# Feed-forward inputs of batches 1 to 7: 16-bit halves split token-major and turned by DMA instead of by TensorE

**Profiler page.** The page is one execution under the profiler, slowest core; times in us unless marked ns, Lnnn a source line. Parts: engine busy times, 40 slices in busy tenths (PEclk is TensorE's granted clock), DMA queues, the critical chain, the costliest instruction groups (busy, mean ns, idle before and its releaser), DMA issues.

```text
span 1719.0 us, 39037 instructions
## 1 busy us (share of the span) xinstructions
PE 1570.1 (91%) x14272; PEld 769.6 (45%) x14272; DVE 1310.6 (76%) x2004; ACT 906.4 (53%) x1585; POOL 1115.4 (65%) x1099
## 2 busy tenths in 40 slices
PE   2789899999999999999999998878999999999997
PEld 1245445445445445444445444433444444444443
DVE  6769869968968969868977976747777777777774
ACT  2664454364354445445545444327666666666662
POOL 0348638828838838828846856958777767777773
PEclk9899999999999999999999998989999999999999
DMA  7031151152142042134124029220110111111101
GB/s 236 5 102 31 28 136 36 30 114 57 25 110 63 21 103 67 28 71 102 26 62 113 21 56 251 46 66 15 36 56 32 60 53 32 54 49 38 38 25 62
DMA packets 214765, 109.80 MB, mean 64 GB/s; under 512 B 133877, under 2 KB 185777, under 8 KB 214577
## 3 DMA queue, kind: packets, MB, share of 16 engines
q1 hardware_dynamic: 214576, 107.37, 23.5%
HBM read 80.57 MB, written 26.76 MB: 62 GB/s over the span
## 4 chain that ended last, share of the span: by engine, by line
PE 64%; DVE 11%; issue 9%; POOL 8%; ACT 5%; DMA 1%; SPq 0%; DVEq 0%; POOLq 0%; ACTq 0%
PE ps_in L781 16%; PE ps_in L941 8%; PE ps_yo L956 7%; PE ps_yd L956 7%; PE ps_in L803 6%; PE ps_s L941 4%; PE ps_t L941 4%; DVE pre L1293 3%; POOL xend L1688 3%; PE ps_yd L855 2%; PE ps_d L843 2%; PE ps_yo L867 2%; PE ps_t L828 2%; PE ps_s L880 2%; POOL y L1708 1%
## 5 line engine op out<-in xcount | busy, mean ns | idle before, releaser
L1089 ACT ACTIVATE decay<-ps_d 128x512 f32<-128x512 f32 x256 | 149.2, 592 | 242.5 <-PE ps_d L843 167.7
L781 PE MATMUL ps_in<-u_hi,w_hi 128*128 128x512 f16 x576 | 222.7, 387 | 33.4 <-DVE pre L1293 16.2
L1688 POOL TENSOR_TENSOR xend<-xpad,decay 128x256 f32<-128x256 f32 x256 | 207.8, 832 | 64.5 <-PE ps_yo L880 44.3
L803 PE MATMUL ps_in<-w_out,zg 128*128 128x512 f32 x512 | 233.0, 609 | 0.9
L781 PE MATMUL ps_in<-u_lo,w_hi 128*128 128x512 f16 x576 | 221.6, 385 | 0.0
L781 PE MATMUL ps_in<-u_hi,w_lo 128*128 128x512 f16 x576 | 221.6, 385 | 0.0
L1794 POOL TENSOR_TENSOR gate_sum<-gate_sum,gate_part 128x512 f32<-128x512 f32 x88 | 142.1, 1615 | 102.8 <-DVE gate_part L1609 102.4
L1381 DVE TENSOR_TENSOR mix<-decay,gb 128x1024 f32<-128x1024 f32 x128 | 194.0, 1516 | 16.9 <-ACT decay L1089 15.9
L1293 DVE SCALAR_TENSOR_TENSOR pre<-ps_in,cws,pre 128x511 f32<-128x511 f32 (+2 forms) x240 | 179.0, 746 | 28.5 <-ACT pre L1029 22.8
L803 PEld LDWEIGHTS ps_in<-w_out,zg 128*128 128x128 f32 x512 | 96.6, 194 | 133.9 <-issue 133.9
L1029 ACT ACTIVATE pre<-ps_in,cb,cws 128x512 f32<-128x512 f32 x80 | 62.3, 779 | 151.0 <-PE ps_in L781 151.0
(11 more groups left out here) (192 smaller groups left out, 3711.7 us busy)
## 6 DMA issues: line engine op xcount, KB each, us to landing
ebc<-e_dram SPq DMA_DIRECT2D x256, 64.0 KB, 2.8
u<-u_t SPq DMA_DIRECT2D x9, 1024.0 KB, 5.8
res<-u_tok SPq DMA_DIRECT2D x32, 256.0 KB, 3.3
x_dram<-res SPq DMA_DIRECT2D x32, 256.0 KB, 2.3
xa<-x_dram SPq DMA_DIRECT2D x8, 1024.0 KB, 5.9
xr<-x_dram SPq DMA_DIRECT2D x32, 256.0 KB, 2.6
out<-xr SPq DMA_DIRECT2D x32, 256.0 KB, 2.0
fw_words<-gu_words SPq DMA_DIRECT2D x32, 176.0 KB, 3.7
```

Of the source, the lines that this page charges most:

```text
L781: last = mm(ps_in[bk][:, :], w[:, k, col:col + P], u[:, k, :], start=(k == 0 and j == 0), stop=(k == KT - 1 and j == 2))
L803: last = mm(ps_in[bk][:, :], zg[:, k, tt * P:(tt + 1) * P], w_out[:, k, :], start=(k == 0), stop=(k == CT - 1))
L1089: ac(decay[:, n % NG, :, :].rearrange("p a b -> p (a b)"), ps_d[n % 2][:, :], ACT.Exp).then_inc(e_done, 1)
L1688: g_.tensor_tensor(xend[:, pairs, :], xpad[:, c % 2, pairs, :], decay[:, g, :, CH - 1:CH].broadcast_to([P, CT, 2 * HD]), ALU.mult).then_in ...
```

**Timings so far.**

| | value |
|---|---|
| time, median of three | 1717.51 us (1714.26 to 1717.83) |
| span of the profiled execution | 1719.0 us |
| PE busy | 1570.1 us, 91% of the span |
| DVE busy | 1310.6 us, 76% |
| ACT busy | 906.4 us, 53% |
| POOL busy | 1115.4 us, 65% |
| DMA queue q1 | 107.37 MB, 23.5% of 16 engines |
| chain that ended last | PE 64%, DVE 11%, issue 9%, POOL 8%, ACT 5% |

**Computes.**

```python
x = _layernorm(x + _L0_attn_ref(x, ...))     # x: (8, 512, 512) float32
x = _layernorm(x + _L0_ffn_ref(x, ...))

def _L0_ffn_ref(x, gate_up_packed, gate_up_scales, down_packed, down_scales):
    w_gu = _dequant_fp4(gate_up_packed, gate_up_scales, 128)    # (2 * 1408, 512)
    w_down = _dequant_fp4(down_packed, down_scales, 128)        # (512, 1408)
    gate_up = jnp.einsum('bsh,oh->bso', x, w_gu)
    gate, up = (gate_up[..., :1408], gate_up[..., 1408:])
    h = silu(gate) * up
    y = jnp.einsum('bsi,hi->bsh', h, w_down)
    rms = jnp.sqrt(jnp.mean(y * y, axis=-1, keepdims=True) + 1e-6)
    return y / rms
```

**Modification.** For batch 0 nothing changes. For batches 1 to 7 ScalarE and VectorE now make the two 16-bit halves directly from `xa`, token-major, into two new buffers `xh16` and `xl16`, one piece for each 128 tokens, at units 12, 18, 24 and 30 (plus 2 for ScalarE and 5 for VectorE). SyncE issues a DMA transpose of a 128x512 16-bit piece into `xt_hi` or `xt_lo` as soon as that piece is there: eight for each batch. TensorE makes no transposes for these batches, and its next period waits for the eight DMAs. In SyncE's order the eight stand behind the load of the second `xr` tile and ahead of the period's stores. The next `xa` is loaded once the halves have been made.

```diff
--- before.py
+++ after.py
@@ -345,6 +345,8 @@
         xt_lo1 = sb2("xt_lo1", [P, KT, L], F16)
         h_hi1 = sb2("h_hi1", [P, FT, L], F16)
         h_lo1 = sb2("h_lo1", [P, FT, L], F16)
+        xh16 = sb2("xh16", [P, TT, DM], F16)
+        xl16 = sb2("xl16", [P, TT, DM], F16)
         p2.close()
 
         xt_hi, xt_lo, h_hi, h_lo = (xt_hi0, xt_hi1), (xt_lo0, xt_lo1), (h_hi0, h_hi1), (h_lo0, h_lo1)
@@ -427,6 +429,9 @@
         tr_full = sem("tr_full")
         xh_done = sem("xh_done")
         xl_done = sem("xl_done")
+        half_hi = sem("half_hi")
+        half_lo = sem("half_lo")
+        xt_in = sem("xt_in")
         gs_in = sem("gs_in")
         gs_done = sem("gs_done")
         gu_full = sem("gu_full")
@@ -458,7 +463,8 @@
 
 
 
-        TURN_AT = [12 + TILE_UNITS * i for i in range(KT)]
+        TURN_AT = [12 + 6 * t for t in range(TT)]
+        XT_IN = 16 * 2 * TT
         TILE_MMS = 3 * FT
         assert UNITS % TT == 0 and 2 * TILE_MMS == 3 * TILE_UNITS
 
@@ -636,7 +642,12 @@
                     sp.dma_start((dn_hi, dn_lo)[part][:, :, cols], dn_dram[part][:, :, cols]).then_inc(gw_in, 16)
 
             def load_xa(f):
-                need(sp, tr_full, f * KT)
+                if isinstance(f, int) and f <= 1:
+                    need(sp, tr_full, f * KT)
+                else:
+                    sp.wait_ge(half_hi, (f - 1) * TT)
+                    settled(sp)
+                    sp.wait_ge(half_lo, (f - 1) * TT)
                 settled(sp)
                 sp.dma_start(xa[:, :, :], x1_dram[bass.ds(f * L, L), :].rearrange("(t p) n -> p t n", p=P)).then_inc(xa_in, 16)
 
@@ -721,6 +732,17 @@
             for tt in range(TT):
                 sp.wait_ge(x1_out[tt], nb * 16)
 
+            def turn(f, par):
+                need(sp, gu_full, (f - 1) * UNITS)
+                settled(sp)
+                for t in range(TT):
+                    sp.wait_ge(half_hi, (f - 1) * TT + t + 1)
+                    settled(sp)
+                    sp.dma_start_transpose(xt_hi[par][:, :, t * P:(t + 1) * P], xh16[:, t, :]).then_inc(xt_in, 16)
+                    sp.wait_ge(half_lo, (f - 1) * TT + t + 1)
+                    settled(sp)
+                    sp.dma_start_transpose(xt_lo[par][:, :, t * P:(t + 1) * P], xl16[:, t, :]).then_inc(xt_in, 16)
+
             def load_xr(f, tt):
                 need(sp, out_out[tt % 2], f * 32 + 16 * (tt // 2))
                 settled(sp)
@@ -740,6 +762,8 @@
                     store_out(p.d - 1, TT - 1)
                 if p.down:
                     load_xr(p.d, 1)
+                if p.next:
+                    turn(p.f + 1, 1 - p.par)
                 if p.down:
                     for tt in range(TT - 1):
                         store_out(p.d, tt)
@@ -880,11 +904,11 @@
                     mm(to[:, :].rearrange("p (q d) -> p q d", d=HD), gb[rows, c % 2, CH:CH + NS], xend[rows, :, h2 * HD:(h2 + 1) * HD],
                        start=True, stop=True).then_inc(s_full, 1)
 
-            def turn(f, tiles):
-
-                pe.wait_ge(xa_in, 16 * (f + 1))
+            def turn(tiles):
+
+                pe.wait_ge(xa_in, 16)
                 for i in tiles:
-                    need(pe, xl_done, f * KT + i - 1)
+                    need(pe, xl_done, i - 1)
                     for t in range(TT):
                         last = tr(ps_t2[i % 2][:, t * P:(t + 1) * P], xa[:, t, i * P:(i + 1) * P], ident[:, :])
                     last.then_inc(tr_full, 1)
@@ -911,7 +935,7 @@
                 if st.kind == "last":
 
                     pe.wait_ge(e_done, nb * SLOTS)
-                    turn(0, range(KT))
+                    turn(range(KT))
                 for name in st.tail:
                     if name[0] == "a":
                         aux(st.proj, 0, int(name[1]))
@@ -960,16 +984,17 @@
 
             def ffn(p):
                 if p.gate:
-                    pe.wait_ge(xh_done, (p.f + 1) * KT)
-                    pe.wait_ge(xl_done, (p.f + 1) * KT)
+                    if p.first:
+                        pe.wait_ge(xh_done, KT)
+                        pe.wait_ge(xl_done, KT)
+                    else:
+                        pe.wait_ge(xt_in, p.f * XT_IN)
                 for u in range(UNITS):
                     if p.gate:
                         gate_up(p, u)
                     if p.down:
                         for at in range(3 * u // 2, 3 * (u + 1) // 2):
                             down(p, at)
-                    if p.next and u in TURN_AT:
-                        turn(p.f + 1, [TURN_AT.index(u)])
 
 
             end = Stage("last", nb - 1)
@@ -1108,17 +1133,20 @@
                         ln_dt(st.proj)
                 tail(st)
 
-            def turn(f, par, tiles):
+            def turn(tiles):
                 for i in tiles:
-                    act.wait_ge(tr_full, f * KT + i + 1)
-                    if i == 0:
-                        need(act, gu_full, (f - 1) * UNITS)
-                    ac(xt_hi[par][:, i, :], ps_t2[i % 2][:, :], ACT.Copy, scale=1024.0).then_inc(xh_done, 1)
+                    act.wait_ge(tr_full, i + 1)
+                    ac(xt_hi0[:, i, :], ps_t2[i % 2][:, :], ACT.Copy, scale=1024.0).then_inc(xh_done, 1)
+
+            def high_half(f, t):
+                act.wait_ge(xa_in, 16 * (f + 1))
+                need(act, xt_in, (f - 1) * XT_IN)
+                ac(xh16[:, t, :], xa[:, t, :], ACT.Copy, scale=1024.0).then_inc(half_hi, 1)
 
             def tail(st):
                 if st.kind == "last":
                     act.wait_ge(dt_dve, nb * DT_STEPS)
-                    turn(0, 0, range(KT))
+                    turn(range(KT))
                     square(st.scan, NC - 1)
                 order = list(st.tail)
                 if "z3" in order:
@@ -1243,7 +1271,7 @@
                     for d, tt in p.tiles(u, 0):
                         squares(d, tt)
                     if p.next and u - 2 in TURN_AT:
-                        turn(p.f + 1, 1 - p.par, [TURN_AT.index(u - 2)])
+                        high_half(p.f + 1, TURN_AT.index(u - 2))
 
             act.wait_ge(gs_done, 1)
             periods(act, ffn)
@@ -1463,11 +1491,17 @@
                             take_out(st, TT - 1)
                             norm_tile(st, TT - 1)
 
-            def turn(f, par, tiles):
+            def turn(tiles):
                 for i in tiles:
-                    dve.wait_ge(xh_done, f * KT + i + 1)
-                    v.scalar_tensor_tensor(xt_lo[par][:, i, :], ps_t2[i % 2][:, :], 1024.0, xt_hi[par][:, i, :],
+                    dve.wait_ge(xh_done, i + 1)
+                    v.scalar_tensor_tensor(xt_lo0[:, i, :], ps_t2[i % 2][:, :], 1024.0, xt_hi0[:, i, :],
                                            ALU.mult, ALU.subtract).then_inc(xl_done, 1)
+
+            def low_half(f, t):
+                dve.wait_ge(half_hi, (f - 1) * TT + t + 1)
+                need(dve, xt_in, (f - 1) * XT_IN)
+                v.scalar_tensor_tensor(xl16[:, t, :], xa[:, t, :], 1024.0, xh16[:, t, :],
+                                       ALU.mult, ALU.subtract).then_inc(half_lo, 1)
 
             def body(st):
                 b = st.scan
@@ -1662,7 +1696,7 @@
                     for d, tt in p.tiles(u, 13):
                         normed(d, tt)
                     if p.next and u - 5 in TURN_AT:
-                        turn(p.f + 1, 1 - p.par, [TURN_AT.index(u - 5)])
+                        low_half(p.f + 1, TURN_AT.index(u - 5))
 
             periods(dve, ffn)
 
```

**Forecast.** The prediction took TensorE to bound the feed-forward part: 1717.5 us minus 12.3 us of transposes gave 1705.2 us, with a us or so perhaps given back in period 0. It predicted 1706 us, range 1700 to 1717 us.

**Outcome.** Change in run time: -0.32%.

| | before | after |
|---|---|---|
| median of 15 executions of each | 1719.66 us | 1713.53 us |
| ratio, with its 95% interval | | 0.9968 (0.9958 to 0.9979) |
| span of the profiled execution | 1719.0 us | 1718.2 us |
| PE busy | 1570.1 us | 1564.8 us |
| DVE busy | 1310.6 us | 1322.4 us |

The change makes the kernel 5.5 us faster by the ratio (1719.66 times 1 - 0.9968; 3.6 to 7.2 us by the interval; the medians differ by 6.1 us), 45% of the 12.3 us forecast (29% to 59%). The profiled execution of the changed kernel was its slowest (timed at 1720.03 us), so the spans say little; the periods of the feed-forward part say more.

What follows compares the result with a forecast made beforehand.

Steps and rivals of the forecast that it cites:

- 12.3 us forecast: Feed-forward part: removing 28 groups of four float32 TensorE transposes, 0.44 us each, was to save 12.3 us almost whole.
- TensorE sets the pace of the feed-forward part: Feed-forward part: TensorE busy for all 50.00 us of 50 us stretches; VectorE 38, ScalarE 34, GpSimd 37 us or less.
- a DMA transpose of 128 KB would take 1 to 4 us: Batches 1 to 7: each of 56 added DMA transposes takes 1 to 4 us, so nothing new is waited for.
- The 68.8 us that it took for a period: Feed-forward part: a period lasts 68.8 us from one load of xa to the next, 67 us without its transposes.
- Its strongest case for slower: DMA transposes take 8 us each, one after another: six periods of 75 us, period 0 later, 1778 us; slower 0.16.
- ScalarE and VectorE keep as many passes over as many elements, and have slack: Making the halves: ScalarE and VectorE do as many passes, from SBUF instead of PSUM, with slack; no cost was counted.
- a us or so: Period 0, shorter and without down matmuls, estimated at 35 us for eight DMA transposes: could give back a us or so.

**Why the prediction was wrong, and what it had right.**

In what follows a period is one batch's turn of the feed-forward part (88 units of about 0.76 us, in each of which TensorE fills one PSUM bank with two gate/up matmuls), and "before" is the kernel before the change.

**What it had right.** It said that TensorE sets the pace of the feed-forward part and that its transposes cost 28 times 0.44 us, 12.3 us. With the transposes gone and nothing put in their place, five of the seven periods that had them took 66.5 to 66.7 us instead of 68.2 us: 1.74 us each in four of them, which would be 12.2 us for seven. It said that a DMA transpose of 128 KB would take 1 to 4 us and that none would be waited for: they take 1.19 us to issue and 2.4 us to land in the median (4.5 us at most), and no wait of TensorE in the changed kernel's feed-forward part is for a DMA. The 68.8 us that it took for a period, from two loads, are 68.2 us from matmul to matmul; nothing hung on that. Its strongest case for slower (8 us each, one after another) didn't come near.

**The step that failed** is "ScalarE and VectorE keep as many passes over as many elements, and have slack". That slack was read from averages: VectorE was busy for 38 of 50 us. But it works through its queue in order, and that queue also empties two of the four PSUM banks that TensorE fills for gate and up, with a read about every 1.5 us (ScalarE empties the other two). The old low halves stood in VectorE's units 17, 39, 61 and 83, between its work on the output tiles; the new ones stand in units 17, 23, 29 and 35, and the last two fall on that work (residual add, statistics, normalization, units 25 to 35). The third low half, 0.69 us long, stands behind a residual add of 0.75 us and delayed VectorE's next reads of the banks: TensorE lost 0.5 us at the first of them and 0.2 us at the second in period 2, 0.6 and 0.4 us in periods 3 and 5, 0.4 us together in 1 and 6. Behind the fourth piece it lost nothing that the trace shows. This is the main cause of the shortfall. Moving the pieces alone shows it: with them at units where VectorE does no tile work (12, 15, 34 and 38 instead of 12, 18, 24 and 30) the kernel took 1709.52 us, a ratio of 0.9937 to before instead of 0.9968. With all four of them on tile work (24, 30, 46, 52) it took 1720.01 us, a ratio of 1.0006, and so lost the whole gain; but there the fourth low half had also grown to 1.64 us, and 0.8 of the 2.0 us that TensorE lost in a period stood behind it.

**Where the 12.2 us went**, by the second profile of the changed kernel, which gained 5.6 us in the seven periods (464.29 - 458.66):

- 3.7 us in periods 1, 2, 3, 5 and 6, where TensorE's only waits are for VectorE: they took 66.88, 67.40, 67.49, 67.48 and 66.88 us, against the 66.48 us of TensorE's own work. With the pieces moved clear of the tiles 2.8 us of this came back (66.48, 66.80, 66.82, 66.80, 66.48 us).
- 1.9 us in period 4, which took 69.52 us against 69.41 us before: about 0.7 us of the same waits, 0.7 us of a longer stall at the loop's boundary, where TensorE idled 1.55 us instead of 0.88 us, and 0.5 us that nothing here traces.
- 1.0 us in period 0, which gained 0.75 us instead of 1.74. It has no down matmuls, and TensorE doesn't set its pace. With neither halves nor transposes it takes 48.72 us, 5.0 us less than before: the kernel before stood there 3.63 us for the load of `xa` at its first transpose, which the prediction overlooked. In the changed kernel TensorE doesn't wait for that load, but the halves cost 4.3 us (53.01 - 48.72), in waits for ScalarE and VectorE between units. The prediction allowed "a us or so" for this period by its DMAs; that the size came out is luck.

**What it wasn't.** The low half did grow: from PSUM it took 673 to 686 ns, from SBUF it takes 683 to 1502 ns (periods 1 to 6). GpSimd pays as well, as here, where VectorE's low half meets GpSimd's add (timelines of the changed kernel, line numbers as in the diff's new side):

```profile
1226.55 0.86 DVE L1503 SCALAR_TENSOR_TENSOR xl<-xa,xh 128x512 f16<-128x512 f32 x1
```

```profile
1225.21 1.65 POOL L1828 TENSOR_TENSOR gate_sum<-gate_sum,gate_part 128x512 f32<-128x512 f32 x1 [2.05 <-DVE gate_part L1643]
1226.83 1.72 POOL L1828 TENSOR_TENSOR up_sum<-up_sum,up_part 128x512 f32<-128x512 f32 x1
```

That `up_sum` add takes 1.27 us when it meets no low half. The Trainium skill, in "SBUF — State Buffer", section "SBUF: two separate sides", says that VectorE and GpSimd share one pair of SBUF ports, held for a whole instruction, and that a VectorE operation with both of its inputs in SBUF contends for it with a GpSimd operation that reads SBUF. The trace agrees: the old low half, with one input in PSUM, kept its 682 ns, and the new one, with both in SBUF, and the add it meets are longer. But in periods 1 to 6 this was not what TensorE waited for in the changed kernel: the first two low halves of a period took 0.85 to 1.50 us and no wait stands behind them, while the third, behind which it waited, took 0.69 to 0.74 us. With the pieces moved clear of the tiles the low halves were longer (median 1106 ns against 794 ns) and the kernel faster. Length does cost where a long low half meets tile work, as the 1.64 us piece above shows, and in period 0, where they took 1.10 to 1.76 us, it may have: no run separates it there. The DMA transposes weigh little too: with the halves made and the DMAs left out the kernel took 1712.64 us, a ratio of 0.9957 (0.9943 to 0.9970), and the waits for VectorE stayed. Whether the DMAs cost the remaining 1 to 2 us or nothing can't be told from the times; the periods show 1.1 us in all, none of it in 1 and 6.

**What stays open.** Between the halves moved clear of the tiles (1709.52 us) and none at all (1703.68 us) lie 5.8 us, most of it in period 0; no run split that between ScalarE, VectorE and GpSimd. Periods 3 and 5 kept 0.3 us each in waits for VectorE with the pieces clear of the tiles, for no reason found. What four short low halves on tile work would cost wasn't measured, as one of them grew. Why the kernel before hardly suffered when its own pieces were put at the new units (ratio 1.0003, 0.4 us more in two periods) was not tested either: the place alone did not cost much as long as TensorE had its transposes in the same stretch.

**What to carry to other kernels.**

Slack of an engine that serves the bottleneck is not its average idle time: ask what stands in its queue just ahead of the instruction that the bottleneck waits for. When work moves from one engine to another, give the pieces left behind places between the server's other bursts; here four numbers made 10.5 us between the best and the worst places tried, about twice the gain of the change itself. Ask also whether a piece grows where it lands: the dearest one had gone from 0.69 to 1.64 us. A DMA transpose of 16-bit data off the critical path was a cheap way to relieve TensorE here (1.1 us for 56 of them, by the periods), with operands ready some 25 us or more ahead.

**What the runs showed of the hardware.**

- A DMA transpose of a 128x512 16-bit piece from SBUF to SBUF takes 1.19 us on SyncE's queue and lands 2.4 us after issue, in the median, beside ordinary transfers; the longest in the profiles of this case took 4.5 us.
- A VectorE operation on 128x512 elements took 682 ns with one input in PSUM and up to 1.76 us with both in SBUF beside a busy GpSimd (period 0), and a GpSimd add beside it 1.72 us instead of 1.27.
- Where the engines' loop goes round, ScalarE stood still for 3.0 to 4.1 us in the profiles of before and after; the load of the next 1024 KB `xa` was in flight for the first part of it, and TensorE then idled 0.9 to 2.0 us. What the engine waits for there was not tried.
- After 1.99 us of idle in one profile TensorE's granted clock fell from 1.00 (2.4 GHz) to 0.50 (1.2 GHz) for some us, and period 4 took 71.40 us; after 1.55 us in another profile of the same kernel it stayed at 1.00, and the period took 69.52 us. In the kernel before it fell to 0.50 in period 0 too, from 1161 to 1163 us, behind the 3.63 us for which TensorE stood for `xa`.
